# A graph layer with a routed feed-forward network: where the second-layer weights are split, and in what order the inputs are loaded

### What does this kernel compute?

```python
# graph layer: only the number of edges that end in a node enters
deg  = zeros(N).at[dst].add(1.0);  c = deg / (N - 1)
bet  = c * noise * 0.1 + c;  clo = 1 / (c + 1e-8);  eig = sqrt(c)
feats = concat([c*W_deg + b_deg, bet*W_bet + b_bet, clo*W_clo + b_clo, eig*W_eig + b_eig])   # 4 x 64 columns
x = x + (relu(feats @ W1 + b1) @ W2 + b2)
# routed layer, top 2 of 8 experts
xn = layernorm(x) * gamma + beta
w, idx = softmax(top_2(xn @ Wr + br))
x = x + sum_e w_e * (gelu(xn @ W1[e] + b1[e]) @ W2[e] + b2[e])
```

### Which lines change?

The weights `w2` are loaded in one transfer, straight into the memory of `w2l`. ScalarE rounds them into `w2h` in eight copies, and VectorE subtracts in place in eight operations, behind the features. The splits of the mix and of the bias move from GpSimd to VectorE, behind the last one-hots. The small loads stand first on the load queue, then the first x tiles, `w2`, and `w1` last. `prep_done` goes, and its waits become waits on what each needs.

```diff
@@ sync
-            for k in range(KD):
-                sp.dma_start(w1r[...], w1[...]).then_inc(S["w1_in"], 16)
-            for b in range(2):
-                sp.dma_start(stage[b]..., w2_dram[b]).then_inc(stage_w2[b], 16)
             sp.dma_start(wr_raw, ...)
...
+            sp.dma_start(bias_f, g_b2.rearrange("(a d) -> a d", a=1)).then_inc(S["bias_in"], 16)
...
             load_x(0)
-            with sp.Fori(1, E // 2) as i:
-                for b in range(2):
-                    sp.wait_ge(S["w2_low"], 2 * i + b - 1)
-                    sp.dma_start(stage[b]..., w2_dram[bass.ds(2 * i + b, 1)]...).then_inc(stage_w2[b], 16)
-
+            sp.dma_start(w2l[:, :].bitcast(F32).rearrange("p (e k d) -> p e k d", e=E, k=KH),
+                         w2.rearrange("e (k p) d -> p e k d", p=P)).then_inc(S["w2_in"], 16)
+            for k in range(KD):
+                sp.dma_start(w1r[...], w1[...]).then_inc(S["w1_in"], 16)
             sp.wait_ge(S["mix_split"], 1)
...
             sp.wait_ge(S["feat_kept"], 16)
-            sp.wait_ge(S["prep_done"], 1)
+            sp.wait_ge(S["bias_moved"], 48)
             load_features(0)
@@ gpsimd
-            with pool.Fori(0, E // 2) as i:
-                for b in range(2):
-                    e = 2 * i + b
-                    pool.wait_ge(S["w2_high"], e + 1)
-                    at = bass.ds(e * EW, EW)
-                    pool.tensor_tensor(w2l[:, at], stage[b], w2h[:, at].bitcast(F32), ALU.subtract).then_inc(S["w2_low"], 1)
...
-            pool.dma_start(bias_f, ...)
-            ... (the bias split)
+            pool.memset(fence[:], 0.0).then_inc(S["consts"], 1)
+            pool.wait_ge(S["consts"], 1)
+            pool.memset(fence[:], 0.0).then_inc(S["carried"], 1)
+            pool.wait_ge(S["bias_split"], 1)
             for q in range(3):
                 pool.dma_start(b2g[32 * q:32 * q + 1, :], bias_p[:, q, :]).then_inc(S["bias_moved"], 16)
-            ... (the mix split, br_bc, prep_done)
@@ scalar
-            with act.Fori(0, E // 2) as i:
-                for b in range(2):
-                    act.wait_ge(stage_w2[b], 16 * i + 16)
-                    act.copy(w2h[:, bass.ds((2 * i + b) * EW, EW)], stage[b]).then_inc(S["w2_high"], 1)
+            act.wait_ge(S["w2_in"], 16)
+            for e in range(E):
+                act.copy(w2h[:, e * EW:(e + 1) * EW], w2l[:, e * EW:(e + 1) * EW].bitcast(F32)).then_inc(S["w2_high"], 1)
@@ vector, behind the last one-hots
+            dve.wait_ge(S["mix_copied"], 2)
+            dve.wait_ge(S["gnn_in"], 16 * GNN_LOADS)
+            dve.wait_ge(S["bias_in"], 16)
+            dve.tensor_tensor(mix, mix, mix_bias, ALU.add)
+            dve.tensor_tensor(br_bc[:], br_bc[:], br_raw[:], ALU.add)
+            then(dve.tensor_copy(bias_p[:, 0, :], bias_f))
+            ... (ten operations in all on mix and bias_f, then bias_split and mix_split)
             dve.wait_ge(S["degree"], 1)
...
-            dve.wait_ge(S["prep_done"], 1)
+            dve.wait_ge(S["bias_moved"], 48)
             then(dve.tensor_copy(fparts[:, 0, :, :], fw[:, 0:5, :]))
...
             dve.tensor_copy(fparts[:, 2, :, :], frest).then_inc(S["feats_ready"], 1)
+            for e in range(E):
+                dve.wait_ge(S["w2_high"], e + 1)
+                at = slice(e * EW, (e + 1) * EW)
+                dve.tensor_tensor(w2l[:, at], w2l[:, at].bitcast(F32), w2h[:, at].bitcast(F32), ALU.subtract).then_inc(S["w2_low"], 1)
@@ tensor
-            pe.wait_ge(S["prep_done"], 1)
+            pe.wait_ge(S["consts"], 1)
+            pe.wait_ge(S["bias_moved"], 48)
...
             pe.wait_ge(S["dest_ready"], GROUPS)
+            pe.wait_ge(S["w2_low"], E)
             turn_x(0, 0, 16)
```

More of the change, by code:

```diff
@@ L38 @@
 SIGNALS = """
-    dst_in small_in gnn_in zeroed numbers consts prep_done spare_sent bias_moved rows_zeroed
-    beta_bc_ready w1_in b1_in b2_in mix_ps mix_copied mix_split mix_placed wrg_ready
+    dst_in small_in gnn_in zeroed numbers consts spare_sent bias_in bias_split bias_moved rows_zeroed
+    beta_bc_ready w2_in w1_in b1_in b2_in mix_ps mix_copied mix_split mix_placed wrg_ready
     w2_high w2_low onehot onehot_used degree sqrt_in sqrt_out feats_ready feat_kept
@@ L135, in gnn_ffn_kernel @@
         weight = sb("weight", [P, 4, 2], F32)
-        stage = [hbuf[:, b, :, :].rearrange("p k n -> p (k n)") for b in range(2)]
         gb = sb("gb", [P, 2, KD], F32)
@@ L250, in gnn_ffn_kernel @@
         sent = [sem(f"s_sent{r}") for r in range(RINGS)]
-        stage_w2 = [sem(f"s_stage_w2_{b}") for b in range(2)]
         xg_in = [sem(f"s_xg_in{r}") for r in range(2)]
@@ L255, in gnn_ffn_kernel @@
         block = ctx.enter_context(nc.Block())
-        w2_dram = w2.rearrange("e (k p) d -> e p k d", p=P)
         def node_parts(dram, first, count):
@@ L293, in _ @@
             sp.dma_start(gb[:, 1, :], beta.rearrange("(k p) -> p k", p=P)).then_inc(S["small_in"], 16)
-            for k in range(KD):
-                sp.dma_start(w1r[:, :].rearrange("p (e k h) -> p e k h", e=E, k=KD)[:, :, k, :],
-                             w1[:, k * P:(k + 1) * P, :].rearrange("e p h -> p e h")).then_inc(S["w1_in"], 16)
-            for b in range(2):
-                sp.dma_start(stage[b].rearrange("p (k d) -> p k d", k=KH), w2_dram[b]).then_inc(stage_w2[b], 16)
             sp.dma_start(wr_raw, wr.rearrange("(k p) e -> p k e", p=P)).then_inc(S["gnn_in"], 16)
@@ L332, in _ @@
             load_x(0)
-            with sp.Fori(1, E // 2) as i:
-                for b in range(2):
-                    sp.wait_ge(S["w2_low"], 2 * i + b - 1)
-                    sp.dma_start(stage[b].rearrange("p (k d) -> p k d", k=KH),
-                                 w2_dram[bass.ds(2 * i + b, 1)].rearrange("a p k d -> p (a k) d")).then_inc(stage_w2[b], 16)
+            sp.dma_start(w2l[:, :].bitcast(F32).rearrange("p (e k d) -> p e k d", e=E, k=KH),
+                         w2.rearrange("e (k p) d -> p e k d", p=P)).then_inc(S["w2_in"], 16)
+            for k in range(KD):
+                sp.dma_start(w1r[:, :].rearrange("p (e k h) -> p e k h", e=E, k=KD)[:, :, k, :],
+                             w1[:, k * P:(k + 1) * P, :].rearrange("e p h -> p e h")).then_inc(S["w1_in"], 16)
             sp.wait_ge(S["mix_split"], 1)
@@ L705, in _ @@
                 onehots(c, c % 4)
+            dve.wait_ge(S["mix_copied"], 2)
[4 more added lines that the diff above has]
+            then(dve.tensor_copy(bias_p[:, 0, :], bias_f))
+            dve.tensor_copy(mix_parts[:, 0, :], mix)
+            then(dve.tensor_tensor(bias_f, bias_f, bias_p[:, 0, :], ALU.subtract))
+            dve.tensor_tensor(mix, mix, mix_parts[:, 0, :], ALU.subtract)
+            then(dve.tensor_copy(bias_p[:, 1, :], bias_f))
+            dve.tensor_copy(mix_parts[:, 1, :], mix)
+            then(dve.tensor_tensor(bias_f, bias_f, bias_p[:, 1, :], ALU.subtract))
+            dve.tensor_copy(bias_p[:, 2, :], bias_f).then_inc(S["bias_split"], 1)
+            then(dve.tensor_tensor(mix, mix, mix_parts[:, 1, :], ALU.subtract))
+            dve.tensor_copy(mix_parts[:, 2, :], mix).then_inc(S["mix_split"], 1)
             dve.wait_ge(S["degree"], 1)
@@ L847, in table_rows @@
                 dve.tensor_copy(slot_row[:, first:end], slot_f[:, 0:n]).then_inc(S["early_table"], 1)
-            dve.wait_ge(S["prep_done"], 1)
+            dve.wait_ge(S["consts"], 1)
             dve.tensor_scalar(valid[:], node_id[:, 0:1], float(TAIL), None, ALU.is_lt)
```

### What did one profiled run look like?

How to read it: one execution, slowest core, us unless ns; L and a number is a source line. 1 busy time by engine, 2 the same in 40 slices (tenths; PEclk the granted TensorE clock), 3 DMA queues, 4 the chain that set the end, 5 groups by cost and what they waited for, 6 DMA issues and landing times.

```text
span 630.8 us, 15715 instructions
## 1 busy us (share of the span) xinstructions
PE 541.7 (86%) x4415; PEld 510.5 (81%) x4416; DVE 494.0 (78%) x1200; ACT 357.9 (57%) x791; POOL 371.6 (59%) x325
## 2 busy tenths in 40 slices
PE   3995787499999768798989898999999999999960
PEld 3984686277777658798979898999999999999960
DVE  5999998167778778877878887888888887888830
ACT  0212300055555636677766786877787777777730
POOL 2577671001777777488886655565565566565654
PEclk9999999999999857899999999999999999999995
DMA  7643100822587455456665454545454454545442
GB/s 270 163 119 98 36 1 1 249 99 71 176 247 217 167 166 199 118 132 141 123 119 90 73 94 68 96 71 95 72 89 78 71 96 85 82 84 83 72 46 33
DMA packets 58792, 69.27 MB, mean 110 GB/s; under 512 B 13075, under 2 KB 45020, under 8 KB 58637
## 3 DMA queue, kind: packets, MB, share of 16 engines
q0 software_dynamic: 21344, 27.65, 24.6%
q1 hardware_dynamic: 37420, 41.31, 23.5%
HBM read 32.05 MB, written 36.87 MB: 109 GB/s over the span
## 4 chain that ended last, share of the span: by engine, by line
PE 38%; DVE 18%; issue 14%; DMA 12%; POOL 10%; DVEq 2%; ACT 2%; POOLq 1%; ACTq 1%; SPq 0%
DMA out_dram<-arena,y_row 11%; PE bank L1012 8%; POOL out_dram L521 7%; PE bank L1054 4%; PE bank L1121 4%; PE bank L1122 4%; PE bank L1123 4%; DVE arena L693 3%; PE bank L1138 2%; PE bank L1139 2%; PE bank L1137 2%; POOL routed L494 2%; PE bank L1072 2%; PE bank L1108 2%; DVE arena L690 2%
## 5 line engine op out<-in xcount | busy, mean ns | idle before, releaser
L521 POOL DMA_INDIRECT out_dram<-arena,y_row x112 | 194.2, 1734 | 34.9 <-issue 33.7
L494 POOL DMA_INDIRECT routed<-arena,dest x98 | 99.1, 1012 | 87.9 <-DVE dest L794 58.4
L611 ACT ACTIVATE hbuf<-bank,b1cur 128x256 f32<-128x256 f32 x224 | 99.7, 472 | 86.8 <-PE bank L1123 86.8
L1121 PE MATMUL bank<-xth,w1cur 128*128 128x256 f32 x448 | 131.4, 293 | 19.6 <-DVE xtl L912 19.5
L1137 PE MATMUL bank<-w2h,hth 128*128 x448 | 130.2, 291 | 0.0
L1123 PE MATMUL bank<-xth,w1cur 128*128 128x256 f32 x448 | 128.4, 287 | 0.0
L1122 PE MATMUL bank<-xtl,w1cur 128*128 128x256 f32 x448 | 128.3, 286 | 0.0
L1138 PE MATMUL bank<-w2l,hth 128*128 x448 | 125.9, 281 | 0.0
L1139 PE MATMUL bank<-w2h,htl 128*128 x448 | 125.8, 281 | 0.0
L1121 PEld LDWEIGHTS bank<-xth,w1cur 128*128 128x128 f32 x448 | 87.2, 195 | 25.3 <-issue 20.4
L1012 PE MATMUL bank<-arena 125*98 125x64 bf16 x800 | 77.6, 280 | 21.3 <-DVE arena L693 21.3
(11 more groups left out here) (178 smaller groups left out, 917.4 us busy)
## 6 DMA issues: line engine op xcount, KB each, us to landing
xg<-routed SPq DMA_DIRECT2D x56, 259.0 KB, 2.9
arena<-in_x_dram SPq DMA_DIRECT2D x6, 896.0 KB, 6.7
w1r<-in_L_ffn_W_dram SPq DMA_DIRECT2D x2, 2048.0 KB, 12.8
hbuf<-in_L_ffn_W_dram SPq DMA_DIRECT2D x8, 512.0 KB, 3.9
out_dram<-arena SPq DMA_DIRECT2D x7, 512.0 KB, 3.6
routed<-pad_rows SPq DMA_DIRECT2D x9, 259.0 KB, 3.9
out_dram<-arena SPq DMA_DIRECT2D x6, 384.0 KB, 2.6
out_dram<-arena,y_row POOLq DMA_INDIRECT x112, 4.1
```

The costliest lines, as they stand in the source:

```text
L494: pool.indirect_dma_start(out=routed[:, :], out_offset=bass.IndirectOffsetOnAxis(dest[0:rows, g % RINGS, k, j:j + 1], 0), in_=ring[g % RIN ...
L521: pool.indirect_dma_start(out=out[:, :], out_offset=bass.IndirectOffsetOnAxis(y_row[:, q, h:h + 1], 0), in_=ybuf[:, q % 2, h, :], in_offse ...
L611: act.activation(hbuf[:, b, m, :], bank[2 + 2 * b + m // 2][:, (m % 2) * TILE:(m % 2 + 1) * TILE], ACT.Gelu, bias=b1cur[:, b, m:m + 1]).th ...
L1121: pe.matmul(o, w1cur[:, b, 0, cols], xth[:, b, k, :], start=(k == 0), stop=False)
```

### What were the times without the change?

| what | value |
|---|---|
| time, median of 3 runs (range) | 635.57 us (633.71 to 637.18) |
| time of the profiled execution, and its span | 632.87 us, 630.8 us |
| PE, PEld busy | 541.7 us (86%), 510.5 us (81%) |
| DVE busy | 494.0 us (78%) |
| ACT busy | 357.9 us (57%) |
| POOL busy | 371.6 us (59%) |
| mean granted TensorE clock | 0.962 |
| HBM read, written | 32.05 MB, 36.87 MB |

### What did the forecast say?

The degree count, where GpSimd's subtractions hinder VectorE and starve TensorE, sets the start of everything behind it. 635.6 - 16.6 saved + 1.5 added on VectorE is about 620.5 us, 8 times in 10 between 613.5 and 627.

### Did it help?

The kernel now needs 3.1% less time.

The changed kernel takes **615.91 us** (median of 4, 614.76 to 616.13) against 635.62 us (the three runs above and one more): ratio 0.9688, 95% interval 0.9658 to 0.9717, that is 18.0 to 21.7 us less. The forecast was 620.5 us within 613.5 to 627. The two profiled executions differ by 18.1 us (632.87 and 614.76; spans 630.8 and 612.7 us). The mean granted clock of that execution is 0.959, before it was 0.962. Some executions of the kernel before, at a granted clock of 0.88, took 657 to 659 us; times and ratios here leave them out.

A forecast was written before the change was run, and what follows sets the result against it.

The forecast's parts named there:

- What bounds the count: Degree count: VectorE never idles, GpSimd's weight subtractions get in its way, and TensorE starves at 48 to 64 matmuls, not 104.
- The count's end: Degree count: 800 matmuls take 75.0 us from 10.4 us, plus 2.8 us mix products; ends near 88 us, not 106.2.
- GpSimd's constants: First chunks of the degree count: GpSimd's constants now fall there and are given 1.5 us, moving its end to 89.6 us.
- What was added on VectorE: Around the count's end: mix and bias split, about 5 us, largely hidden; with the bias-move wait, 1.5 us on the path.
- The subtractions in the gap: Between feature store and first tile's output: eight subtractions on VectorE, 9.8 us, just fit its 10.3 us of free time.
- The stages behind: Everything after the degree count: the same work begun earlier, so nearly all of the 16.6 us saved should arrive.
- The way to slower: Slots: TensorE's clock four hundredths lower over 390 us costs about 16 us; with subtractions spilling, near 639 us; slower chance 0.03.
- the two allowances: Degree count and just behind: 1.5 us for GpSimd's constants, and 1.5 us for VectorE's splits and the bias-move wait.
- TensorE's pace behind the mix products: Later part of the degree count: matmuls assumed at the undisturbed rate of 23.99 us for 256.

### Why was the prediction right, and its number too high?

The main cause of the 19.7 us between the medians (635.62 to 615.91 us; 18.0 to 21.7 by the interval) is that GpSimd no longer subtracts while VectorE makes the one-hots of the degree count. Put back there alone, with loads and all else as changed, the subtractions bring the kernel to 633.3 us; where only the two w1 loads were put back ahead of the small ones, it took 615.44 us in the same session. The difference is 17.9 us; the two kernels differ in the subtractions and in w1's place, and w1's place alone left the time where the whole change had it (615.91 us). By the traces the feature store, from which on the kernels do the same work, starts at 111.34 us before the change, at 93.09 us after it and at 109.72 us with the subtractions put back: 16.6 of the 18.25 us. The other 1.6 us belong to the rest of the change; no run divides them.

**What bounds the count, and how the two engines meet.** Forecast: VectorE never idles in the count, GpSimd's subtractions slow it, TensorE starves. Right. The traces sharpen it: one subtraction makes one one-hot operation about 2.16 us longer (0.96 to 3.13 us, 0.68 to 2.84 us), and the others keep their length. Eight of them are 17.0 us before, and 16.9 us where they were put back. There ScalarE and the DMA engines stood still from 48 to 60 us, GpSimd was busy throughout, and 5 VectorE operations fell into those 12 us, where 17 do without the subtractions; so it is GpSimd that slowed it. GpSimd alone takes 2.34 us for one, so nearly its whole duration is lost to VectorE. The Trainium skill, page "SBUF — State Buffer", section "Who interferes with whom", states that a VectorE instruction with two SBUF inputs contends with a GpSimd instruction that reads SBUF, and that the contention is over a shared pair of ports, an exclusive lock. The loss of 2.16 us against 2.34 us agrees, and so does the absence of any loss where VectorE's second operand lay in a TensorE bank (0.42 us with and without GpSimd beside it). The traces show who stood aside and for how long; that it is the ports is what that page of the Trainium skill states.

**The count's end.** Forecast: 75.0 us for 800 matmuls and 2.8 us for the mix products from 10.4 us on, near 88 us, plus 1.5 us for GpSimd's constants, 89.6 us. Measured: 87.9 us (37.63 + 50.28). The path is right; the constants are over-sized. They ran from about 8 to 14 us. TensorE's first matmul came 4.25 us after the edge ends had landed (10.60 us) where it was 3.95 us (10.38 us), and its first 256 matmuls took 24.28 us where they took 23.99 us: together 0.6 us in place of 1.5 us. The 544 matmuls behind the mix products took 50.28 us, 92.4 ns each, where the forecast took the 93.7 ns of the first 256: 0.7 us less.

**What was added on VectorE.** Forecast: splits and bias moves leave 1.5 us on the path. Measured: nothing. From the degrees being read to the feature store it is 5.1 us before (106.28 to 111.34 us) and 5.1 us after (88.03 to 93.09 us). The splits take 3.6 us (83.93 to 87.54 us) and end 0.5 us before VectorE reads the degrees. That margin is thin: in the kernel with the subtractions back on GpSimd, VectorE came last, and the splits stood on the path from 100.7 to 104.2 us, with 0.5 us of waiting for the bias moves behind them.

**The subtractions in the gap.** Forecast: 9.8 us in 10.3 us in which VectorE idles for the features' way to memory and back, they just fit. Right: 9.16 us, and 1.40 us to spare. With them left out altogether the kernel took 616.69 us, and with them on GpSimd in the same gap 616.8 us; with w1 loaded first it took 615.44 us. The intervals are 2 to 3 us to either side, and none of the three stands apart from the changed kernel (615.91 us, measured in another session).

**The stages behind.** Forecast: the same work begun earlier, nearly all arrives. Right: from the feature store to the end it is 519.5 us before and 519.6 us after; the traces of four variants lie at 519.6 to 523.1 us, so single traces show this to a few us only. The way to slower, a clock that falls further over the slots, did not happen: the granted clock is 0.97 over the last 390 us in both kernels, and 0.962 and 0.959 over the two executions.

**The number.** 620.5 us was 4.6 us too high. It allowed for 15.1 us won ahead of the feature store, and 18.25 us were. The terms that were mis-sized are the two allowances, 1.5 us for the constants and 1.5 us for the splits and moves, which measured 0.6 us and nothing, and TensorE's pace behind the mix products, 0.7 us. They account for 3.1 us. The rest, about 1.5 us, is spread between runs: by the traces the store moved 18.25 us, by the medians the gain was 19.7 us.

Open: what the splits' move is worth alone, as no run moved only them. On GpSimd they made VectorE's one-hots 3.5 us longer, by the rows; on VectorE they take 3.6 us themselves. That costs nothing in the changed kernel because TensorE ends the count 3.9 us after VectorE's last one-hot. For the same reason not all that VectorE won arrived: its last one-hot ends 20.4 us earlier, the count 18.25 us.

### What carries over to other kernels?

Before work is given to GpSimd because it is idle, see what VectorE does in that stretch: beside back-to-back VectorE operations with two operands in SBUF, each 128x1024 subtraction on GpSimd cost nearly its whole duration on VectorE (2.16 of 2.34 us), and in a stretch where VectorE paces TensorE that is time of the kernel. In a group whose mean is high, read the durations one by one: here a few operations, longer by one same amount, were operations standing aside, not a slow engine. And look for a round trip in which the pacing engine idles; the work that fitted in it here was free (9.16 us in 10.5 us), but count what is left (1.40 us, and 0.5 us for the splits) before more is put there. Where the pacing engine is freed, look for the next one: here TensorE now sets the end of the count.

### What did the runs show of the hardware?

- The first GpSimd subtraction before the change is recorded with 18.35 us against a median of 3.06 us. It was released at 22.45 us, and from then to 38.79 us VectorE began 21 operations, all at full speed; GpSimd got through only when VectorE paused 0.21 us for TensorE. With the subtractions put back, the first one, recorded from 36.94 us, let one operation (37.73 us) pass and got through at 38.62 us, again at a pause of 0.20 us. Later ones got through at the next change of operation, without a pause. Why the first differs was not settled.
- With the subtractions put back, once the first had got through, the two engines took turns one for one: eight subtractions in 24.15 us (3.02 us each, against 2.34 us alone) beside eight lengthened VectorE operations.
- A split on one or five partitions was cheap on VectorE and not on GpSimd: the 5x256 subtraction took 0.41 us on VectorE and 1.25 us on GpSimd beside the one-hots. The 1.25 us may hold time spent standing aside; no run has this operation on GpSimd alone.
